# Moving work between VectorE, ScalarE and GpSimd in the scan and degree stages, with more weight staging

## The diff under test

- Scan: `times_b` on VectorE covers three of the four channel blocks and waits for a copy of the B row that ScalarE makes from PSUM into SBUF (`copy_b`); GpSimd makes the product of the last block with this copy (`last_times_b`).
- Before the scan: the Relu of the step sizes moves from ScalarE to VectorE, and three of the four products `u = delta * xs` from VectorE to GpSimd.
- Degrees: VectorE adds the tiles of `adj` and keeps the maximum as they arrive; the counting goes beside the first product with `adj`. ScalarE takes the projected values out of PSUM and scales the later tiles. The sum of the counts over partitions goes from GpSimd to TensorE.
- Expert stages: `f1` has 6 staging buffers and `f3` has 8, where both had 4; the place of some waits of ScalarE and of the second half of the weight splits changes.

```diff
@@ -74,6 +74,7 @@
 T_ITEMS = KD * NC
 STAGES = [
     ("g0", T_ITEMS, 2 * NT),
+    ("cnt", NC, 0),
     ("t_f0", T_ITEMS, 0),
     ("f0", NB * 2, NU),
     ("g1", 0, NT),
...
@@ -106,13 +107,13 @@
 
 FB = {**ROUTED, **DENSE}
 PIECES = {k: 2 * fb * KD * P // PIECE for k, fb in FB.items()}
-BUFFERS = {"f0": 4, "da": 2, "f1": 4, "dz": 2, "f2": 2, "f3": 4}
+BUFFERS = {"f0": 4, "da": 2, "f1": 6, "dz": 2, "f2": 2, "f3": 8}
 UNITS = {"f0": NB, "da": 1, "f1": NB, "dz": 1, "f2": 2, "f3": NB}
 KEY = {"f0": 0, "da": 1, "f1": 1, "dz": 1, "f2": 2, "f3": 3}
 Q = {}
 STAGED = []
 W_HI = []
-_loads, _held, _his = [0] * 4, [None] * 4, {"act": 0, "pool": 0}
+_loads, _held, _his = [0] * 8, [None] * 8, {"act": 0, "pool": 0}
 ORDER = {}
 for _s in ("f0", "da", "f1", "dz", "f2", "f3"):
     _n = PIECES[_s]
...
@@ -283,17 +284,20 @@
                "f3": row_buffers(work[:, 5120:6144], 4)}
         wp = {8: wparts[:, :, :, :, :],
               4: wflat[:, 0:8 * PIECE].rearrange("p (s w q n) -> p s w q n", s=2, w=2, q=2)}
-        wide_stage = {"f0": wflat[:, 8 * PIECE:12 * PIECE].bitcast(F32), "f1": xT[:, 0:2 * PIECE],
-                      "f3": adjT[:, 0:2 * PIECE]}
+        wide_stage = {"f0": [wflat[:, 8 * PIECE:12 * PIECE].bitcast(F32)], "f1": [xT[:, 0:2 * PIECE], work[:, 6144:6144 + 2 * PIECE]],
+                      "f3": [adjT[:, 2 * i * PIECE:2 * (i + 1) * PIECE] for i in range(3)]}
 
         def staged(stage_, b):
-            return stage[:, b, :] if b < 2 else wide_stage[stage_][:, (b - 2) * PIECE:(b - 1) * PIECE]
+            return stage[:, b, :] if b < 2 else wide_stage[stage_][b // 2 - 1][:, b % 2 * PIECE:(b % 2 + 1) * PIECE]
 
         hraw = xn[:, :, :].rearrange("p t n -> p (t n)")[:, 0:4 * CW].rearrange("p (r n) -> p r n", r=4)
         cnt = work[:, 4096:4096 + N]
         mxp = work[:, 4096 + N:4096 + 2 * N]
+
+        mx_all = work[:, 8192:8192 + N]
+        mx = V[:, 0:N]
         cmp = [V[:, N + 704 * i:N + 704 * (i + 1)] for i in range(2)]
-        nB = V[:, 0:N]
+        nB = row[:, 0:N]
 
         iota_j = dsp[:, 0:P]
         _c = P
...
@@ -508,6 +519,9 @@
                         load_biases(stage_, k, chosen[k])
                     if at == 2:
                         wide_free()
+                    if at == 4 and stage_ == "f1":
+
+                        sp.wait_ge(y_done, Y0["da"] + NT + 1)
                     load_piece(stage_, k, chosen[k], i)
 
             def load_rows(stage_):
...
@@ -571,19 +585,11 @@
                 n_const += 1
             assert n_const == N_CONST
 
-            pool.wait_ge(adj_in[0], DMA)
-            for j in range(1, NT):
-                pool.wait_ge(adj_in[j], DMA)
-                if j > 1:
-                    pool.wait_ge(tile_sum, j - 1)
-                nc.gpsimd.tensor_tensor(row[:, 0:N], adj3[:, 0, :] if j == 1 else row[:, 0:N], adj3[:, j, :], ALU.add)\
-                    .then_inc(tile_sum, 1)
-
-            pool.wait_ge(part_done, 1)
+            pool.wait_ge(tile_max, 1)
+            pool.wait_ge(v_ready, 2)
+            pool.partition_all_reduce(mx_all, mxp, P, bass.bass_isa.ReduceOp.max).then_inc(all_done, 1)
+
             pool.wait_ge(y_used, Y_BANKS + Y0["f0"])
-            pool.partition_all_reduce(nB, cnt, P, bass.bass_isa.ReduceOp.add).then_inc(all_done, 1)
-            pool.partition_all_reduce(row[:, 0:N], mxp, P, bass.bass_isa.ReduceOp.max).then_inc(all_done, 1)
-
             pool.dma_start(g2n, a["g2n"]).then_inc(gw_in, DMA)
             pool.dma_start(bias[:, :], a["bias3"].broadcast_to([P, D])).then_inc(bias_in, DMA)
 
...
@@ -618,7 +624,8 @@
                 pool.wait_ge(idx_set, ROUTE[stage_] + 1)
                 pool.wait_ge(xd_out, 2 * DMA * (ROUTE[stage_] + 1))
                 if stage_ == "f0":
-                    pool.wait_ge(all_done, 2)
+                    pool.wait_ge(all_done, 1)
+                    pool.wait_ge(h_done, H0["cnt"] + NC)
                 gather(stage_, 0)
                 gather(stage_, 1)
 
...
@@ -650,12 +657,29 @@
             for dst, key in ((mwin, "mwin"), (mwx, "mwx"), (mwdt, "mwdt"), (mwo, "mwo")):
                 pool.dma_start(dst, a[key]).then_inc(mw_in, DMA)
 
+            for d in range(DB - 1):
+                pool.wait_ge(m_delta, d + 1)
+                nc.gpsimd.tensor_tensor(u[:, d, :], delta[:, d, :], xs[:, d, :], ALU.mult).then_inc(m_u, 1)
+
+            def last_times_b(k):
+
+                c, n = divmod(k, DS)
+                pool.wait_ge(m_bs, k + 1)
+                if c and n == 2:
+                    pool.wait_ge(m_y, c)
+                nc.gpsimd.tensor_tensor(dBx[k % 2][:, DB - 1, :], u[:, DB - 1, c * MW:(c + 1) * MW], Bs[k % 2], ALU.mult)\
+                    .then_inc(m_dbp, 1)
+
+            pool.wait_ge(m_u, DB)
+            last_times_b(0)
             for k in range(NC * DS):
 
                 pool.wait_ge(m_cs, k + 1)
                 if k >= 2:
                     pool.wait_ge(m_acc, k - 1)
                 for h in range(2):
+                    if h and k + 1 < NC * DS:
+                        last_times_b(k + 1)
                     b = slice(2 * h, 2 * h + 2)
                     pool.wait_ge(m_h, DB * k + 2 * h + 2)
                     nc.gpsimd.tensor_tensor(hC[k % 2][:, b, :], hS[k % 2][:, b, :],
...
@@ -870,13 +894,21 @@
 
 
             pe.wait_ge(ones_set, 1)
-            pe.wait_ge(tile_sum, NT - 1)
+            pe.wait_ge(tile_sum, 1)
             for t in range(NT):
                 last = nc.tensor.matmul(psM[1][0:rows(t), t:t + 1], row[:, t * P:t * P + rows(t)], ones[:, 0:1],
                                         start=(t == 0), stop=(t == NT - 1), skip_group_check=True)
             last.then_inc(deg_done, 1)
-            pe.wait_ge(v_ready, 1)
-            attend(y, range(NT), lambda j: adj3[:, j, :], 0, V3, D)
+            y = attend(y, range(NT - 1), lambda j: adj3[:, j, :], 0, V3, D, v_ready)
+
+            pe.wait_ge(part_done, 1)
+            i = H0["cnt"]
+            for c in range(NC):
+                pe.wait_ge(h_used, i + 1)
+                nc.tensor.matmul(psH[i % H_BANKS][:, 0:CHUNK_W[c]], ones[:, 0:1].broadcast_to([P, P]),
+                                 cnt[:, c * CW:c * CW + CHUNK_W[c]], start=True, stop=True).then_inc(h_done, 1)
+                i += 1
+            attend(y, (NT - 1,), lambda j: adj3[:, j, :], 0, V3, D)
 
             pe.wait_ge(const_in, DMA * N_CONST)
             transposes(xn, "t_f0", "f0", "f0")
...
@@ -959,6 +991,7 @@
                 c, n = divmod(k, DS)
                 if k:
                     pe.wait_ge(m_db, k)
+                    pe.wait_ge(m_bs, k)
                 nc.tensor.matmul(psB[:, 0:MW], ident[0:48, DR + n:DR + n + 1].broadcast_to([48, P]),
                                  dbc[:, c * MW:(c + 1) * MW], start=True, stop=True).then_inc(m_b, 1)
                 if k:
...
@@ -1102,6 +1135,11 @@
 
                 def hidden_hi(k, p):
                     g = PAIR0[stage_] + k * pairs + p
+
+                    if p == 0 and k >= 2:
+                        act.wait_ge(y_done, Y0[stage_] + U0[k - 1] + 1)
+                    elif p == 0 and stage_ == "f1":
+                        act.wait_ge(y_done, Y0["da"] + CHUNK_T[1][-1] + 2)
                     act.wait_ge(h_used, H_BANKS + H0[stage_] + k * pairs + p + 1)
                     nc.scalar.activation(hB[fb][k % 2][0][:, 2 * p:2 * p + 2, 0:UW[k] * P],
                                          hraw[:, g % 4, 0:2 * UW[k] * P].rearrange("p (f n) -> p f n", f=2),
...
@@ -1110,17 +1148,12 @@
                 for k in range(NB):
                     b, loads = B_LOAD[stage_, k]
                     w = UW[k] * P
-                    act.wait_ge(b_in[b], 2 * DMA * loads)
-
-                    if k >= 2:
-                        act.wait_ge(y_done, Y0[stage_] + U0[k - 1] + 1)
-                    elif stage_ == "f1":
-                        act.wait_ge(y_done, Y0["da"] + CHUNK_T[1][-1] + 2)
 
                     if k + 1 < NB:
                         for i in range(firsts):
                             block_weights_hi(stage_, k + 1, i)
                         block_input_hi(stage_, k + 1)
+                    act.wait_ge(b_in[b], 2 * DMA * loads)
                     for p in range(pairs):
                         i, g = H0[stage_] + k * pairs + p, PAIR0[stage_] + k * pairs + p
                         if g:
...
@@ -1133,8 +1166,9 @@
                         last.then_inc(h_used, 1)
                         if p:
                             hidden_hi(k, p - 1)
+                        if p == firsts:
+                            block_weights_hi(stage_, k, firsts)
                     hidden_hi(k, pairs - 1)
-                    block_weights_hi(stage_, k, firsts)
                 assert firsts == pairs // 2
 
             def dense(stage_, func, after):
...
@@ -1171,20 +1205,38 @@
 
             ln_root("g0", (0,))
             take_transposes("g0", root="g0")
+            for t in range(NT):
+                y = Y0["g0"] + t
```

(133 more changed lines are left out.)

## What the kernel has to compute

```python
# layer 0, graph part: degrees and normalised adjacency
rowsum = adj.sum(axis=1)
d_inv_sqrt = jnp.where(rowsum > 0, rowsum ** (-0.5), 0.0)
normalized_adj = d_inv_sqrt[:, None] * adj * d_inv_sqrt[None, :]
out = jax.nn.relu((normalized_adj @ x) @ W + b)
...
# layer 1, graph part: the number of entries > 0 in each row
head = (incidence_m > 0).astype(incidence_m.dtype)
head = head / jnp.maximum(jnp.sqrt(jnp.sum(head * head, axis=-1, keepdims=True)), EPS)
inc = incidence_m + head
out = (inc @ cur) / jnp.sum(inc, axis=-1, keepdims=True)
...
# layer 2, feed-forward part: the state-space scan, 512 channels x 16 states
delta = jax.nn.softplus(dt @ dt_proj_w.T + dt_proj_b)
dA = jnp.exp(jnp.einsum('bld,dn->bldn', delta, A))
dBx = (delta * xs)[..., None] * Bm[:, :, None, :]
def step(h, inp):
    dA_t, dBx_t, C_t = inp
    h = dA_t * h + dBx_t
    return (h, jnp.einsum('bdn,bn->bd', h, C_t))
h0 = jnp.zeros((b, D_INNER, D_STATE), x.dtype)
_, ys = lax.scan(step, h0, (dA.transpose(1, 0, 2, 3), dBx.transpose(1, 0, 2, 3), Cm.transpose(1, 0, 2)))
...
# feed-forward parts of layers 0, 1 and 3: two of eight experts per token
h = jax.nn.gelu(xf @ W1[e] + b1[e])
out = out + w[:, e:e + 1] * (h @ W2[e] + b2[e])
```

## The kernel as it stood

| | |
|---|---|
| device time, median of 3 runs | 1773.66 us (1770.51 to 1775.99) |
| the profiled execution | 1766.2 us, span 1764.4 us |
| TensorE busy | 1363.0 us (77%) |
| VectorE busy | 1293.2 us (73%) |
| ScalarE busy | 760.8 us (43%) |
| GpSimd busy | 579.7 us (33%) |
| mean granted TensorE clock | 0.888 of full speed |
| chain that ended last, by engine | TensorE 34%, VectorE 33%, DMA 11%, issue 9%, ScalarE 9%, GpSimd 2% |

### Profiler output for the unedited kernel

One profiled execution on the slowest core, in us unless ns is written; L12 is line 12 of the kernel. 1 busy time (PEld: TensorE's weight loads), 2 busy tenths in 40 slices (PEclk: granted clock), 3 DMA queues, 4 the chain that ended last, 5 costly groups with the idle time before them and its releaser, 6 DMA issues.

```text
span 1764.4 us, 21640 instructions
## 1 busy us (share of the span) xinstructions
PE 1363.0 (77%) x7944; PEld 978.7 (55%) x7944; DVE 1293.2 (73%) x1891; ACT 760.8 (43%) x1355; POOL 579.7 (33%) x348
## 2 busy tenths in 40 slices
PE   2692677398889899888947878798797999388983
PEld 2582565285778775566413333233556777367873
DVE  7656588867488885667579999999555556668785
ACT  1001567005377785222494545545251112167772
POOL 8003444000167650000005666656100000046762
PEclk7695799698899999899957999999899999589997
DMA  6002576302268873101000000000220000357884
GB/s 224 1 25 78 165 228 194 104 25 63 79 222 266 262 246 103 54 1 39 0 0 0 0 1 0 0 1 0 89 109 19 0 1 1 105 179 261 255 259 162
DMA packets 70726, 168.49 MB, mean 95 GB/s; under 512 B 16226, under 2 KB 37852, under 8 KB 70108
## 3 DMA queue, kind: packets, MB, share of 16 engines
q1 hardware_dynamic: 60716, 132.24, 23.5%
q0 software_dynamic: 9904, 34.87, 5.6%
HBM read 149.96 MB, written 17.12 MB: 95 GB/s over the span
## 4 chain that ended last, share of the span: by engine, by line
PE 34%; DVE 33%; DMA 11%; issue 9%; ACT 9%; POOL 2%; SPq 1%; DVEq 0%; ACTq 0%; POOLq 0%
PE psY L848 13%; DVE work L1883 11%; PE psY L812 4%; PE psH L797 4%; DMA stage<-in_w 4%; PE psY L860 3%; DMA xT<-in_w 3%; PE psY L770 3%; ACT xn L1130 2%; DVE wparts L1408 2%; PE psH L754 2%; DVE work L1878 2%; DMA adjT<-in_w 2%; DVE x L1582 2%; DVE xn L1378 1%
## 5 line engine op out<-in xcount | busy, mean ns | idle before, releaser
L661 POOL TENSOR_TENSOR work<-work,wparts 128x904 f32<-128x904 f32 x96 | 201.6, 2101 | 237.3 <-DVE work L1883 232.8
L770 PE MATMUL psY<-wparts,work 128*128 128x256 f16 x1740 | 211.3, 283 | 51.0 <-DVE wparts L1408 48.8
L754 PE MATMUL psH<-V,wparts 128*128 128x256 f16 (+1 forms) x2160 | 207.3, 255 | 25.4 <-DVE wparts L1408 16.0
L770 PEld LDWEIGHTS psY<-wparts,work 128*128 128x128 f16 x1740 | 174.0, 101 | 83.0 <-DVE wparts L1408 57.4
L982 PE MATMUL psH<-work,ident 128*128 128x452 f32 x384 | 176.6, 589 | 45.2 <-POOL work L661 31.1
L1883 DVE TENSOR_TENSOR_SCAN work<-psM,carry,work 128x452 f32<-128x452 f32 x192 | 206.3, 1134 | 0.0
L754 PEld LDWEIGHTS psH<-V,wparts 128*128 128x128 f16 x2160 | 178.7, 98 | 49.5 <-DVE wparts L1408 18.9
L1290 ACT ACTIVATE psM<-adjT,mA 128x452 f32<-128x452 f32 x192 | 123.1, 642 | 152.9 <-DVE work L1883 152.9
L595 POOL DMA_INDIRECT V<-xd_f,gi x32 | 40.9, 1277 | 339.3 <-DVEq L1527 330.7
L982 PEld LDWEIGHTS psH<-work,ident 128*128 128x128 f32 x384 | 69.2, 198 | 149.8 <-issue 72.5
L1542 DVE SCALAR_TENSOR_TENSOR work<-xn,work 128x512 f16<-128x512 f32 (+1 forms) x180 | 115.3, 671 | 45.6 <-ACT work L1106 45.4
(11 more groups left out here) (293 smaller groups left out, 2384.1 us busy)
## 6 DMA issues: line engine op xcount, KB each, us to landing
stage<-in_w SPq DMA_DIRECT2D x102, 512.0 KB, 4.1
xT<-in_w SPq DMA_DIRECT2D x36, 512.0 KB, 7.1
adjT<-in_w SPq DMA_DIRECT2D x36, 512.0 KB, 6.8
wparts<-in_w SPq DMA_DIRECT2D x18, 512.0 KB, 6.0
adjT<-in_adj SPq DMA_DIRECT2D x11, 677.0 KB, 16.5
adjT<-in_adj POOLq DMA_DIRECT2D x1, 7447.0 KB, 21.8
tmp<-in_b SPq DMA_DIRECT2D x30, 128.0 KB, 4.9
b<-in_b SPq DMA_DIRECT2D x28, 128.0 KB
```

The source lines that it names most:

```text
L661: nc.gpsimd.tensor_tensor(hC[k % 2][:, b, :], hS[k % 2][:, b, :], Cs[k % 4].rearrange("p (o n) -> p o n", o=1).broadcast_to([P, 2, MW]), A ...
L754: last = nc.tensor.matmul(psH[i % H_BANKS][:, f % 2 * w:(f % 2 + 1) * w], wp[fb][:, ws, 0, wq, (kk * fb + f) * P:(kk * fb + f + 1) * P], x ...
L770: last = nc.tensor.matmul(psY[y % Y_BANKS][:, 0:D], hB[fb][s][hq][:, f, h * P:(h + 1) * P], wp[fb][:, ws, 1, wq, f * D:(f + 1) * D], start ...
```

## A guess before measuring

The prediction took VectorE as the scan's limit, with little room on TensorE. Gains of 22 us (scan), 19 us (degrees and layer norm) and 8 us (f1, f3) sum to 49 us, from 1773.7 to about 1725 us, range 1698 to 1745 us.

## Timing with the edit

Run time went down by 3.5%.

The kernel takes 1709.8 us (1707.6 to 1712.9), against 1772.1 us for the kernel before in the same comparison: a ratio of 0.9649 with a 95% interval of 0.9623 to 0.9675, 62 us faster. The profiled execution took 1712.9 us, with a span of 1711.1 us, 53 us under that of before.

A forecast was written before the change was run, and what follows sets the result against it.

The forecast's parts named there:

- the staging of weights: Expert stages f1 and f3: more staging smooths the weight loads, 4 us each, 8 us in all.
- not much room: In f1: DMA at 286 GB/s, share 0.88, and TensorE busy 17.3 of 20 us leave 4 us to gain.
- The scan: VectorE limits it; a pass falls from 6.15 to about 5.65 us, 48 passes give 24 us, counted as 22.
- the tie between TensorE and the new copy: In the scan: if the clock fell and a pass took 7.2 us, 50 us lost, about 1795 us; chance of slower 0.04.
- 5.6 us of TensorE's work a pass at a clock of 0.90: In the scan: TensorE's work would now fill the pass, expected at about 5.65 us.
- The stage ahead of the scan: Before the scan: equal pieces of work are traded between three engines, for a gain of 0.
- The degree part: Start of the kernel: 14 us from earlier scaled values, 8 us around the second layer norm, less 3 us; sum 19 us.
- additions of 3.95 us beside GpSimd: At the start: VectorE's operations on adj took 3.95 us beside GpSimd's additions, 1.56 us without; degrees ready near 55 us.
- The reductions of GpSimd: Second layer norm: three instructions of 5.88 us stood beside them; their leaving gives 8 us with what precedes.
- the count's matmuls: In the degree work at the start: they cost 3 us, taken off the gain there.

## Review

### Why the prediction's time held although its terms did not

**The main cause of the outcome is the staging of weights, which the prediction priced at 8 us.** f1 and f3 are the expert stages of layers 1 and 3. With 6 staging buffers in f1 and 8 in f3 and nothing else changed, the kernel went from 1769.7 to 1742.7 us; with the moved waits and the earlier splits as well, from 1772.4 to 1736.0 us. That is 36 us, where the whole change gave 62 us. With the moved waits and splits alone it took 1766.6 us against 1769.7 us. The prediction read the DMA engines' 286 GB/s and TensorE's 17.3 busy of 20 us as "not much room", and this step failed. The 20 us that it read were those of f1 with the most GB/s: over 160 us around them the engines moved 254 GB/s, and with the larger buffers 295 GB/s over 60 us, so 286 was no ceiling. And both figures are averages over a loop of loads, splits and matmuls in which a load could not be issued before the split that freed its buffer: SyncE stood at that wait for 110.0 of 160 us, and with more buffers for 22.9 us. ScalarE's waiting for weights fell from 36.9 to 17.3 us, TensorE's waiting for split weights from 16.9 to 10.5 us, and TensorE's busy time in such a stretch rose from 142.8 to 149.5 us. The room was the 17 us of idle time that the 160 us still held, and there are two such stages of 18 blocks each.

**The scan was priced at 22 us and gave 9 us alone** (1772.4 to 1763.6 us). The product by B became shorter by about what its elements said (96.5 to 74.0 us), GpSimd kept up, and an undisturbed pass fell from 6.15 to 5.68 us. What the sum left out is ScalarE's order. The new copy of the B row stood between two decays, so that a scan waited for a decay, the decay for the copy, and the copy for TensorE. In steady passes TensorE is early enough. At the start and behind the end of a chunk it isn't: VectorE finishes a chunk while TensorE idles, and TensorE then has to accumulate before it makes the next B row. The timeline of VectorE in the kernel after, at the first end of a chunk (start us, us, engine, line):

```profile
1006.75 1.57 DVE L1951 TENSOR_TENSOR work<-wparts,psY 128x1356 f32<-128x1356 f32 x1
1008.24 3.25 DVE L1956 TENSOR_TENSOR_SCAN work<-psM,carry,work 128x452 f32<-128x452 f32 x3
1014.53 1.16 DVE L1956 TENSOR_TENSOR_SCAN work<-psM,carry,work 128x452 f32<-128x452 f32 x1 [3.04 <-ACT psM L1342]
```

The copy and the decay behind it on ScalarE:

```profile
1013.42 0.55 ACT L1356 ACTIVATE wparts<-psY 128x452 f32<-128x452 f32 x1 [3.35 <-PE psY L995]
1013.86 0.64 ACT L1342 ACTIVATE psM<-adjT,mA 128x452 f32<-128x452 f32 x1
```

Four such waits, in the first and the third pass and behind the two inner ends of a chunk, make 9.9 us, and 22.5 less 9.9 is 12.6 us, near the 13.5 us by which the stage is shorter in the traces. The traces lose 1.7 us ahead of the scan and 3.0 us behind it again, which leads to the 9 us. With the copy moved behind the second decay the scans waited for 0.1 us, the stage took 294.5 instead of 301.8 us, and the kernel 1697.7 us. The prediction named the tie between TensorE and the new copy, but only as a way in which all passes get slower; it came at the few passes where TensorE starts from idle. Its figure of 5.6 us of TensorE's work a pass at a clock of 0.90 was of a window wider than the scan: from 933 to 1236 us, inside the scan, it was 254.0 us, 5.3 us a pass, at 0.95.

**The stage ahead of the scan, priced at 0, costs 1.7 us in the traces** (228.1 to 229.8 us from the combining of f1 to the first product by B). GpSimd's product `u = delta * xs` runs beside VectorE's polynomial, whose first step then takes 2.45 us instead of 1.57 us on average.

**The degree part was priced at 19 us and gave 23 us** alone (1772.4 to 1749.4 us). The first product with `adj` was expected near 60 us and started at 58.4 us instead of 74.8 us. The reason that the prediction gave for it, additions of 3.95 us beside GpSimd, was only a small part: with the ten additions back on GpSimd the product started at 61.2 us, and the kernel took 1710.2 us, as long as the kernel after. The rest is the order of the work. Before, VectorE had the copies of V out of PSUM and seven of the eleven counts in its order ahead of the degrees, and TensorE's projection of V waited 18.6 us for those copies; now ScalarE makes the copies and VectorE counts behind the scaling. What each of these two moves gives was not tried by itself.

**The reductions of GpSimd were priced at 8 us, and the traces agree with the size; that both reductions caused it is not shown.** From the start of the product to the first block of f0 the prediction counted 8 us for the second layer norm, less 3 us for the count's matmuls. In the traces two instructions of the layer norm take 0.17 and 1.07 us instead of 4.43 and 5.88 us, 9.1 us less, and the product takes 2.6 us more with the matmuls in it. With the 16.5 us ahead of the product these make 23.0 of the 23.3 us by which f0 starts earlier. With one reduction of 4.24 us put back beside the layer norm, its instructions became 1.6 us longer, f0 started 1.4 us later, and the kernel took 1709.2 us, no change that the times can show. In the kernel before two reductions stood there, of 8.11 and 4.33 us; the two together were not put back.

The Trainium skill states, in "SBUF — State Buffer", section "🔬 SBUF: two separate sides", that VectorE and GpSimd share a pair of ports as an exclusive lock, for which a GpSimd operation that reads SBUF competes with a VectorE operation that has two inputs in SBUF or runs in a two-port mode. The traces agree for the first kind: with both inputs in SBUF a maximum took 3.84 to 4.31 us beside GpSimd's additions and 1.58 us alone, and the product by B, which has one input in PSUM, took 1.54 us beside GpSimd's multiplications. The layer norm's instruction has one input tensor in SBUF and was slowed too (2.02 instead of 1.06 us); whether it ran in such a mode no run here shows.

So it was luck that the total came out: 1725 us was near the measured 1710 us because errors compensated. There were 28 us too little for the staging and 4 us too little for the degrees, 13 us too much for the scan, and 6 us by which the parts together give less than their sum.

### What to carry to other kernels

Read a ring of buffers from the waits at both of its ends, not from bandwidth or the compute engine's busy share: here the loader stood for 110 of 160 us at "buffer free" while the engine that splits the weights stood for 36.9 us at "not yet loaded", and that pair priced the next buffer. The loader's wait alone does not: with the larger ring it still stood for 90.0 us. When work is moved to an engine that makes something for the critical one, list what stands ahead of each of its instructions in its own order, at the borders of the loop and not only in a steady pass. And where two engines slow each other, the work's order may matter more than which of the two has it.

### What was unexpected of the hardware

Behind a chunk of the scan TensorE restarts at the lower of its two levels. Two windows of the kernel after (us of the window, then busy us and instructions of TensorE, its weight loads, VectorE, ScalarE and GpSimd, then the granted clock, the DMA share and GB/s):

```profile
1007.00:1012.00 5.00, 5.00 (x8) 2.20 (x8) 4.49 (x4) 0.64 (x1) 2.49 (x2) 0.54 0.01 3
1014.00:1017.00 3.00, 3.00 (x9) 1.44 (x8) 2.47 (x2) 2.26 (x5) 1.14 (x1) 1.00 0.00 0
```

After 6.75 us of idle time the same eight matmul records took 5.66 us at a clock of 0.54, near the level of 1.2 GHz, and 3.30 us a few microseconds later at 1.00, the level of 2.4 GHz. These 2.4 us stand ahead of the B row for which the copy waited, and so would explain most of the scans' wait of 3.04 us there; the kernel before had the same slow stretch behind a chunk (6.14 us for eight records after 7.08 us of idle time), and its scans waited for nothing.

The 3 us that the stretch behind the scan lost go with the clock too: 53 us there in the kernel before had a granted clock of 0.97, and 57 us in the kernel after 0.91. The same loss of 3 us stands in the kernels with the degree part alone and the scan part alone (both 0.91) and not in the one with the expert stages' part alone (0.97); why the clock differs there is open.
